# Scores and logits of an attention on two halves of the matmul array, with operands split in two parts

### Which function is being tuned?

```python
q = (x_norm @ Wq + bq).reshape(B, S, H, hd).transpose(0, 2, 1, 3)   # B 8, S 512, H 16, hd 8
k = (x_norm @ Wk + bk).reshape(B, S, H, hd).transpose(0, 2, 1, 3)
v = (x_norm @ Wv + bv).reshape(B, S, H, hd).transpose(0, 2, 1, 3)
q = apply_rope(q)
k = apply_rope(k)
q = q * (1.0 / jnp.sqrt(jnp.float32(hd)))
scores = jnp.einsum('bhqd,bhkd->bhqk', q, k)
attn = jax.nn.softmax(scores, axis=-1)
out = jnp.einsum('bhqk,bhkd->bhqd', attn, v)
```

### What does the change do?

Query and key are split into two parts held in four bytes (float32r, 12 bits each) instead of three bf16 parts; the four products of parts take 32 rows. To these come one row of zeros and ones (so the logits have 33 rows), and two rows with minus the maximum, for the scores alone (35). Heads of the first half stand on rows 0 and up, heads of the second half on rows 64 and up, and a quad is two heads of each half. The output projection's rows are loaded in the new order of heads. In a unit TensorE now issues scores, logits, scores, logits, and the order of the logits is turned so that the logits are always in the other half than the scores. The splitting has two steps instead of four.

```diff
-KR0 = STACK + 2
+HALVES = 2
+HROWS = HALVES * HALVES * HD
+ROWS = HROWS + 1
+KR0 = ROWS + HALVES
+LANE = 64
...
+def pair_left(sp, rows, parts_d, signal, first):
+
+    at, n, columns = rows.shape
+    src = parts_d.rearrange("a (d h) s -> (a d) (h s)", h=H)[:, first * columns:(first + n) * columns]
+    sp.dma_start(rows, src.unsqueeze(1).to_broadcast([src.shape[0], HALVES, n * columns])).then_inc(sem(signal), 16)
+
+
+def pair_right(sp, rows, parts_d, signal, first):
+
+    at, n, columns = rows.shape
+    src = parts_d.rearrange("b (d h) s -> d b (h s)", h=H)[:, :, first * columns:(first + n) * columns]
+    for a in range(HALVES):
+        k = a * at // HALVES
+        sp.dma_start(rows[k:k + at // HALVES], src).then_inc(sem(signal), 16)
...
-        QS = w1_rows[0:KR0, 0:half_row].bitcast(BF16).rearrange("p (h s) -> p h s", h=H)
-        KS = w1_rows[0:KR0, half_row:2 * half_row].bitcast(BF16).rearrange("p (h s) -> p h s", h=H)
+        QS = sb("QS", [P, H // 2, S])
+        KS = sb("KS", [P, H // 2, S])
...
-        block_weights, FIRSTS = 16 * 9, 8
+        block_weights, FIRSTS = 16 * 19, 8
+
+        def logit_of(n):
+            g, m = n // (QUAD * T), n % (QUAD * T)
+            c, o = m // (2 * T), 1 - m // T % 2
+            return QUAD * g + 2 * o + c, m % T
+
+        def operands(h, rows):
+            g, o, c = h // QUAD, h % QUAD // 2, h % 2
+            lane = slice(LANE * o, LANE * o + rows)
+            return QS[lane, 2 * g + c, :].bitcast(F32R), KS[lane, 2 * g + c, :].bitcast(F32R)
...
-        def rest_of(eng, i, z):
-            eng.wait_ge(*turn(high, i, z + 1))
-            eng.tensor_tensor(rot[:, z, 1, :], rot[:, z, 0, :], part[:, z, 0, :], ALU.subtract
-                               ).then_inc(sem(rest), 1)
-
         def low_of(eng, i, z):
-            eng.wait_ge(*turn(mid, i, z + 1))
-            eng.tensor_tensor(part[:, z, 2, :], rot[:, z, 1, :], part[:, z, 1, :], ALU.subtract
-                               ).then_inc(sem(low), 1)
+            eng.wait_ge(*turn(high, i, z + 1))
+            eng.tensor_tensor(rot[:, z, 1, :], rot[:, z, 0, :], top[:, z, :], ALU.subtract).then_inc(sem(low), 1)
...
             def stack(n, g):
 
-                hs = slice(QUAD * g, QUAD * g + QUAD)
-                stack_left(sp, QS[0:STACK, hs, :], q_d, stacked[g], QUAD * g)
-                stack_right(sp, KS[0:STACK, hs, :], k_d, stacked[g], QUAD * g)
+                for o in range(2):
+                    rows, pairs = slice(LANE * o, LANE * o + HROWS), slice(2 * g, 2 * g + 2)
+                    pair_left(sp, QS[rows, pairs, :], q_d, stacked[g], H // 2 * o + 2 * g)
+                    pair_right(sp, KS[rows, pairs, :], k_d, stacked[g], H // 2 * o + 2 * g)
...
             def logits(i, n):
 
-                h, t = n // T, n % T
+                h, t = logit_of(n)
...
-                pe.matmul(FB[n % BANKS][:, :], QS[0:STACK, h, t * P:(t + 1) * P], KS[0:STACK, h, :],
-                          start=True, stop=True).then_inc(sem(filled), 1)
+                q, k = operands(h, ROWS)
+                pe.matmul(FB[n % BANKS][:, :], q[:, t * P:(t + 1) * P], k, start=True, stop=True).then_inc(sem(filled), 1)
...
-                for kk in range(2):
-                    kt = 2 * w + kk
-                    pe.wait_ge(*turn(exped, i, 2 * (UQ * g + j) + kk - 1))
-                    pe.matmul(ST[:, kk, :], KS[0:KR0, h, kt * P:(kt + 1) * P], QS[0:KR0, h, :],
-                              start=True, stop=True).then_inc(sem(scored), 1)
+                if j == 0 and kk == 0:
+                    pe.wait_ge(*turn(mstacked, i, 64 * (g + 1)))
+                kt = 2 * w + kk
+                q, k = operands(h, KR0)
+                pe.wait_ge(*turn(exped, i, 2 * (UQ * g + j) + kk - 1))
+                pe.matmul(ST[:, kk, :], k[:, kt * P:(kt + 1) * P], q, start=True, stop=True).then_inc(sem(scored), 1)
...
-                        scores(i, g, j)
-                        if j == 5 and has_quad(g, 1, n1):
-                            turn_max(*next_quad(i, g))
-                        if ahead(i, g, j, n1):
-                            b, ns = ahead(i, g, j, n1)
-                            for n in ns:
+                        b, ns = ahead(i, g, j, n1) or (i, [])
+                        for kk in range(2):
+                            scores(i, g, j, kk)
+                            if kk == 1 and j == 5 and has_quad(g, 1, n1):
+                                turn_max(*next_quad(i, g))
+                            for n in ns[kk:kk + 1]:
                                 logits(b, n)
```

More of the change, by code:

```diff
@@ L9 @@
 BF16 = mybir.dt.bfloat16
+F32R = mybir.dt.float32r
 I32 = mybir.dt.int32
@@ L158, in _ @@
                                base=0, pattern=[[-1, P]], channel_multiplier=1)
-def spread(rows):
-    return rows[:, :].unsqueeze(1).to_broadcast([rows.shape[0], H, S])
 def norm_signals(sig, per):
@@ L597, in layer0_attention @@
         b2 = sb("b2", [P, D])
-        rope = sb("rope", [P, 4, S])
-        rot = sb("rot", [P, 2, 2, S])
-        part = sb("part", [P, 2, PARTS, S], BF16)
         w1_rows = expert_w1[:, :, :].rearrange("p e f -> p (e f)")
-        half_row = H * S // 2
-        QS = w1_rows[0:KR0, 0:half_row].bitcast(BF16).rearrange("p (h s) -> p h s", h=H)
-        KS = w1_rows[0:KR0, half_row:2 * half_row].bitcast(BF16).rearrange("p (h s) -> p h s", h=H)
+        rope = w1_rows[:, 0:4 * S].rearrange("p (c s) -> p c s", s=S)
+        rot = w1_rows[:, 4 * S:8 * S].rearrange("p (z c s) -> p z c s", c=2, s=S)
+        top = sb("top", [P, 2, S])
+        QS = sb("QS", [P, H // 2, S])
+        KS = sb("KS", [P, H // 2, S])
         w2_rows = expert_w2[:, :, :, :].rearrange("p e f d -> p (e f d)")
         blank = w2_rows[:, 0:E0 * ROW].rearrange("p (e c) -> p e c", e=E0)
-        one = sb("one", [2, S], BF16)
+        fixed = w1_rows[0:33, 8 * S:9 * S]
         V = sb("V", [P, T, H, 32])
@@ L611, in layer0_attention @@
         parted = sb("parted", [P, T, 2 * QUAD], BF16)
-        less = sb("less", [2 * QUAD, 2, S], BF16)
+        less = sb("less", [2 * QUAD, 2, S])
         identb = sb("identb", [P, P], BF16)
@@ L627, in layer0_attention @@
         tail_c["ns"] = sb("tns", [P, T])
-        q_d = nc.dram_tensor("a_q", [PARTS, P, S], BF16).ap()
-        k_d = nc.dram_tensor("a_k", [PARTS, P, S], BF16).ap()
+        q_d = nc.dram_tensor("a_q", [HALVES, P, S], F32).ap()
+        k_d = nc.dram_tensor("a_k", [HALVES, P, S], F32).ap()
         FB = [ctx.enter_context(nc.psum_tensor(f"a_F{n}", [P, S], F32)) for n in range(BANKS)]
@@ L652, in layer0_attention @@
         ffn, summed_up = sig("ffn"), sig("summed_up")
-        summed, high, rest, mid, low = (sig(name, 2) for name in ("summed", "high", "rest", "mid", "low"))
-        q_stored, k_stored = sig("q_stored", 16), sig("k_stored", 16)
-        stacked = [sig(f"stacked{g}", 16 * (1 + PARTS)) for g in range(NQ)]
+        summed, high, low = (sig(name, 2) for name in ("summed", "high", "low"))
+        q_stored, k_stored = sig("q_stored", 16 * HALVES), sig("k_stored", 16 * HALVES)
+        stacked = [sig(f"stacked{g}", 16 * 2 * (1 + HALVES)) for g in range(NQ)]
         mhigh, mlow, mturned, mset = sig("mhigh", NQ), sig("mlow", NQ), sig("mturned", NQ), sig("mset", NQ)
-        mstacked = sig("mstacked", 32 * NQ, 33)
+        mstacked = sig("mstacked", 64 * NQ, 65)
         scored, exped = sig("scored", 2 * UNITS), sig("exped", 2 * UNITS, 2)
@@ L674, in layer0_attention @@
         CHOICES = {5: "a", 7: "b", 13: "c", 14: "d", 15: "e", 16: "f", 17: "g", 22: "h"}
-        LATE_HIGHS, LATE_MIDS = {1: 0, 6: 1}, {3: 0, 8: 1}
+        LATE_HIGHS = {1: 0, 6: 1}
         def pieces(u, tail, n1, n2, routed):
@@ L735, in ahead, with head_of @@
             return b, [(UQ * q + n) * 2, (UQ * q + n) * 2 + 1]
-        block_weights, FIRSTS = 16 * 9, 8
+        block_weights, FIRSTS = 16 * 19, 8
[7 more added lines that the diff above has]
+            return QS[lane, 2 * g + c, :].bitcast(F32R), KS[lane, 2 * g + c, :].bitcast(F32R)
+        def head_of(g, j):
+            return H // 2 * (j // 2) + 2 * g + j % 2
         def spin(eng, i, z):
@@ L746, in spin, with low_of @@
                                ).then_inc(sem(summed), 1)
-        def rest_of(eng, i, z):
+        def low_of(eng, i, z):
             eng.wait_ge(*turn(high, i, z + 1))
-            eng.tensor_tensor(rot[:, z, 1, :], rot[:, z, 0, :], part[:, z, 0, :], ALU.subtract
-                               ).then_inc(sem(rest), 1)
-        def low_of(eng, i, z):
-            eng.wait_ge(*turn(mid, i, z + 1))
-            eng.tensor_tensor(part[:, z, 2, :], rot[:, z, 1, :], part[:, z, 1, :], ALU.subtract
-                               ).then_inc(sem(low), 1)
+            eng.tensor_tensor(rot[:, z, 1, :], rot[:, z, 0, :], top[:, z, :], ALU.subtract).then_inc(sem(low), 1)
         r.stale = [sem(s) for s in signals] + flags
@@ L769, in _ @@
```

(64 more changed lines are left out.)

### What did one profiled run look like?

The page is one execution under the profiler, slowest core; times in us unless marked ns, Lnnn a source line. Parts: engine busy times, 40 slices in busy tenths (PEclk is TensorE's granted clock), DMA queues, the critical chain, the costliest instruction groups (busy, mean ns, idle before and its releaser), DMA issues. The chain is left out here.

```text
span 1787.3 us, 37567 instructions
## 1 busy us (share of the span) xinstructions
PE 1461.8 (82%) x11726; PEld 967.3 (54%) x11726; DVE 1275.2 (71%) x3482; ACT 935.4 (52%) x1914; POOL 694.0 (39%) x812
## 2 busy tenths in 40 slices
PE   3999999999999729994388988888888887847993
PEld 1234333443343319994255766666666665627993
DVE  6577888888888435554876879697878786734555
ACT  2377777777776505562435555454545443314652
POOL 3123442533521335553233434544444541233552
PEclk8599999999999869997689999899999998968997
DMA  6211111111120422222654443434444434132225
GB/s 157 63 44 53 51 53 46 53 58 59 41 68 16 153 101 69 71 72 80 170 151 117 121 128 104 132 112 124 122 116 120 133 110 138 33 127 55 73 70 162
DMA packets 122419, 166.39 MB, mean 93 GB/s; under 512 B 21490, under 2 KB 96018, under 8 KB 121586
## 3 DMA queue, kind: packets, MB, share of 16 engines
q1 hardware_dynamic: 113330, 145.69, 28.3%
q0 software_dynamic: 8896, 18.30, 3.0%
HBM read 116.04 MB, written 47.60 MB: 92 GB/s over the span
## 5 line engine op out<-in xcount | busy, mean ns | idle before, releaser
L1124 DVE TENSOR_REDUCE a_M<-a_F 128x1 f32<-128x512 f32 x512 | 325.8, 683 | 91.1 <-PE a_F L1318 89.1
L1025 ACT ACTIVATE L_W<-a_ST 128x512 f32<-128x512 f32 x512 | 276.8, 595 | 90.6 <-PE a_ST L1359 89.8
L2028 ACT ACTIVATE L_W<-c_ST 128x1024 f32<-128x1024 f32 x160 | 163.4, 1021 | 191.6 <-PE c_ST L2408 136.2
L2630 ACT ACTIVATE L_hT<-L_P,L_W1s 128x128 f32<-128x128 f32 x600 | 171.5, 367 | 142.9 <-PE L_P L2711 110.7
L2616 POOL DMA_INDIRECT L_yd<-L_ys,L_di x150 | 163.0, 1087 | 151.7 <-DVE L_ys L2662 147.8
L489 POOL DMA_INDIRECT L_xd<-L_XN,L_place_i x128 | 124.4, 972 | 145.9 <-issue 131.3
L1359 PE MATMUL a_ST<-L_W 74*128 74x512 bf16 x512 | 169.0, 396 | 12.8 <-ACT L_W L1025 6.3
L1318 PE MATMUL a_F<-L_W 72*128 72x512 bf16 x512 | 167.7, 404 | 8.1 <-DVE a_M L1124 7.2
L2702 PE MATMUL L_P<-L_xT,L_W1s 128*128 128x128 f32 x1200 | 161.1, 278 | 0.0
L2711 PE MATMUL L_P<-L_W,L_hT 128*128 x1200 | 159.2, 276 | 0.1
L2407 PE MATMUL c_ST<-ident,c_SD 128*128 128x128 f32 x512 | 151.1, 295 | 7.4 <-ACT L_W L2028 7.4
(11 more groups left out here) (430 smaller groups left out, 3173.0 us busy)
## 6 DMA issues: line engine op xcount, KB each, us to landing
c_QS<-c_q SPq DMA_DIRECT2D x32, 504.0 KB
c_QS<-c_rd SPq DMA_DIRECT2D x32, 378.0 KB
L_xg<-L_xd SPq DMA_DIRECT2D x150, 64.5 KB
L_W<-a_q SPq DMA_DIRECT2D x32, 288.0 KB
L_W<-a_k SPq DMA_DIRECT2D x96, 96.0 KB
L_W<-c_k SPq DMA_DIRECT2D x96, 96.0 KB
L_W<-in_L_w SPq DMA_DIRECT2D x8, 1024.0 KB, 12.9
c_QI<-c_r SPq DMA_DIRECT2D x32, 216.0 KB
```

The costliest lines, as they stand in the source:

```text
L1025: act.activation(PT[:, j, kk, :], ST[:, kk, :], ACT.Exp).then_inc(sem(exped), 1)
L1124: dve.tensor_reduce(M[:, t, h:h + 1], FB[n % BANKS][:, :], AX_X, ALU.max).then_inc(sem(maxed), 1)
L2028: act.activation(PT[:, j, :, :], ST[:, :, :], ACT.Exp).then_inc(sem(exped), 1)
L2630: act.activation(hT[:, n % 2, f, :], PS[2 + 2 * (n % 2) + f // 2][:, (f % 2) * P:(f % 2 + 1) * P], func, bias=W1s[:, n % WB, F + f:F + f + ...
```

### What were the times without the change?

| | before |
|---|---|
| time, median of 3 | 1782.03 us |
| time of the profiled execution | 1789.06 us |
| its span | 1787.3 us |
| PE (TensorE matmuls) busy | 1461.8 us, 82% |
| DVE (VectorE) busy | 1275.2 us, 71% |
| ACT (ScalarE) busy | 935.4 us, 52% |
| POOL (GpSimd) busy | 694.0 us, 39% |

### What happened to the run time?

Change in run time: +1.3%.

The changed kernel takes 1804.58 us (median of 10, 1787.06 to 1813.7) against 1781.52 us for the kernel before (10 runs), a ratio of 1.0129 with a 95% interval of 1.0088 to 1.017: it is slower. The profiled execution took 1807.45 us, with a span of 1805.5 us.

What follows compares the result with a forecast made beforehand. TensorE was taken to bound the first attention; relieved, it leaves VectorE, 88% busy, to set 478 instead of 530 us, a gain of about 50 us, with opening and clock effects small: 1735 us, range 1695 to 1790.

Steps and rivals of the forecast that it cites:

- What bounds the kernel: In the first attention, TensorE sets the pace: busy 509.6 of 530 us, while VectorE and ScalarE mostly wait for it.
- The overlap by rows: In the first attention, scores and logits in different halves of the array run at once; inferred from overlap by columns.
- The rival: Score and logit matmuls cost 0.53 to 0.60 us without overlap, making about 2040 us; chance of slower 0.14.
- The clock may fall in TensorE's new gaps, a few us.: In the first attention, gaps newly left in TensorE's work may lower its clock, costing a few us.
- The relief of TensorE: In the first attention, scores and logits fall from 319 to about 170 us; VectorE then sets the pace, gaining about 50.
- The opening and the copies: Less splitting saves perhaps 2 us, ten small loads cost about as much; DRAM copies keep their DMA share of 0.16.

### Why was the prediction wrong?

It said 1735 us, faster; the kernel takes 1804.58 us, slower by 1.3%.

**What bounds the kernel: right.** The prediction said that TensorE sets the pace in the first attention, busy for 509.6 of 530 us at a clock of 0.97. One more matmul per unit in the changed kernel, with 512 columns on 128 rows, bore that out: a full-clock unit grew from 1.98 to 2.16 us.

**The overlap by rows: right.** It was inferred from products that overlap by columns. In the trace a matmul of scores and one of logits in the other half start within 10 ns, and the next pair starts 0.33 us later. This agrees with the Trainium skill, "TensorEngine Tiling (Array Packing)", Key Properties, by which tiles operate independently and run matmuls in parallel. The rival, that four-byte operands cost 0.53 to 0.60 us each, is refuted: put in the same half, with no overlap, they followed each other every 0.24 to 0.34 us at full clock.

**The step that failed: "The clock may fall in TensorE's new gaps, a few us."** It was mis-sized, and its mechanism was wrong. The granted clock of 70 to 600 us went from 0.97 to 0.85; between the first and the last exponential TensorE spent 179 us at half clock instead of 46. The 47 units wholly at half clock (2.99 us each) and the 20 that straddle a change of clock (3.34 us) took 75 us more than as many full-clock units of 1.98 us; in the kernel before the same sum is 17 us. Against these 58 us stands the gain at full clock, 256 units x (2.08 - 1.98) = 26 us. What is left, 32 us, is what the stage grew by (548.8 to 580.6 us). Some of the 58 us is gaps that fall into such units, so not all of it is shown to be the clock's. The rest of the span gave 14 us back: 3 us in the opening, and 10 in later stages that the change doesn't touch. Those stages took 1181 us in this trace of the kernel before, whose execution was 7.5 us longer than the median, and 1167 to 1177 us in the traces of the changed kernel and all the variants of either, so no cause in the change is shown for them.

**The main cause: the change cut the rows of the scores and logits from 72 and 74 to 33 and 35, and with so few rows the clock fell, and stayed low, even when TensorE was never idle.** Three runs show it:

- The kernel before, in bf16 and with the same matmuls in the same order but on 33 rows in place of 72 and 74 (so with other values in them), took 2027.78 us against 1782.76; from 473 to 481 us of its span TensorE was busy for 8.00 of 8 us at a clock of 1.00, then the clock fell, and from 482 to 559 us it was busy for 77.00 of 77 us at 0.50.
- The changed kernel without overlap, scores and logits in the same half, took 2024.54 us; from 310 to 420 us it had no gap either: 110.00 of 110 us busy at 0.50.
- The changed kernel with all 64 rows of each half in its matmuls, the added ones adding zero, kept the clock at 0.97. The stage took 525.5 us with 30 us at half clock, instead of 580.6 with 179, and the kernel 1776.32 us instead of 1804.58. That is level with the kernel before (ratio 0.9987, 0.9948 to 1.0025), although its first exponential came at 75.0 us instead of 57.8, because of the way in which the added rows were set.

What starts a fall is not shown. Few rows alone don't start one at once: the kernel without overlap also ran 100 us at 1.00, busy for 99.77 of them. Nor do the gaps by themselves: in the 64-row kernel the same idle 1.83 us stands at the same place, and the clock stays at 1.00 behind it. Where the clock did fall behind such a gap, it was low for 3 to 7 us with 64 rows and for 7 to 24 us with 33 and 35. The Trainium skill, "TensorE: Matmul & The Clock Gate", Part 1: The HAM clock gate, says that the clock is set by how busy the matmul engine has been. The traces here disagree if "busy" is read as the busy time of the profile: that was whole, 110.00 of 110 us, and the clock was at 0.50. Whether rows of the halves that carry data instead of zeros would act otherwise was not tried.

**The relief of TensorE: mis-sized too.** The prediction let the 319 us of scores and logits fall to about 170, so that TensorE would need some 360 of the 530 us and VectorE, 88% busy, would set the pace: 478 us, a gain of about 50 us. The 170 came true: at full clock the four matmuls of a unit take 0.66 us, 169 us for 256 units. But the 319 us were busy time, which counts each matmul up to its end, while the next one starts earlier. In the kernel before the four took 0.97 us, from the first score to the value products:

```profile
259.23 0.60 PE L1359 MATMUL a_ST<-L_W 74*128 74x512 bf16 x2
259.67 0.60 PE L1318 MATMUL a_F<-L_W 72*128 72x512 bf16 x2
260.20 1.06 PE L1338 MATMUL a_PV<-L_W,a_V 128*32 128x512 f32 x8
```

That makes a relief of at most 256 x (0.97 - 0.66) = 79 us (an estimate from these rows), not 149. So the path did not move to VectorE: with the clock kept up, in the 64-row kernel, TensorE was still busy for 493.31 of 530 us and VectorE for 421.48, 80%. The stage took 525.5 us against 548.8, a gain of 23 us; 12 of these lie in the first batch, where the kernel before spent 32 us at half clock.

Some waits don't depend on TensorE's work at all: in the batches with routing VectorE waits about 2.5 us for an addition that GpSimd does behind eight row scatters, and TensorE then idles 1.5 to 1.9 us. With that addition ahead of the scatters the gap came back 2.17 us long at another place, where VectorE copies and scales rows instead of taking maxima, and the kernel took 1814.94 us.

The opening and the copies were sized about right: the prediction expected 2 us won and about as much lost, the first exponential came 3.2 us earlier, and the DMA share stayed at 0.16.

### What carries over to other kernels?

When a change makes matmuls narrower in rows, don't take its gain at the old clock: read the granted clock of the stretch after it first, beside the busy time, which can be whole at half clock. Where rows of the array are free, zeros in them cost no matmul time here (pairs still followed each other every 0.33 us) and gave back 28 us of the kernel's time; but set them where nothing waits: with copies that set them the first exponential came 49 us later, with fills on GpSimd 20 us. Price matmuls in a row by the time from one start to the next, not by their busy time. And before pricing the relief of one engine, look for waits between the others that stay as they are.

### What did the runs show of the hardware?

- TensorE at half clock for over 100 us while busy for all of it: 110.00 of 110 us, with matmuls of 33 and 35 rows among the others. The same kernel also had 100 us at full clock. With 64 rows or more in the same places (two halves, or 72 and 74 rows in one piece) the clock was 0.95 to 0.97 over 70 to 600 us; with 33 and 35 it was 0.85.
- Row halves really run side by side: two matmuls of 512 columns in different halves start within 10 ns, and pairs follow each other every 0.33 us. The four of a unit took 0.66 us so, and 1.15 us in the same half.
- Matmuls of float32r with 33 to 35 rows and 512 columns in the same half started 0.24 to 0.34 us apart at full clock and lasted 0.40 to 0.50 us; the products of ordinary f32 with 512 columns on 128 rows last 0.60 us. No run here measured how many bits float32r keeps.
